# Root, scales and split of the third weight package placed in other attention units, two filler matmuls left out

**Profiler page.** One profiled execution on the slowest core, in us unless ns is written; L12 is line 12 of the kernel. 1 busy time (PEld: TensorE's weight loads), 2 busy tenths in 40 slices (PEclk: granted clock), 3 DMA queues, 4 the chain that ended last, 5 costly groups with the idle time before them and its releaser, 6 DMA issues.

```text
span 567.9 us, 11516 instructions; the slowest of 8 cores (565.0 to 567.9 us)
## 1 busy us (share of the span) xinstructions
PE 500.9 (88%) x3788; PEld 371.9 (65%) x3788; DVE 431.3 (76%) x1254; ACT 404.2 (71%) x802; POOL 268.0 (47%) x455
## 2 busy tenths in 40 slices
PE   1989878898999999999999999999997979686776
PEld 0467645577868787876887777778785868362224
DVE  3878875978788788788888888876856884736995
ACT  1776768488678668868866865875786745788782
POOL 2103640397378278557838736864681211207001
PEclk9999989899999999999999999999997989969999
DMA  6402011003003000300300100010253000000000
GB/s 178 162 3 112 5 65 48 1 1 113 1 1 109 5 2 0 113 2 1 113 1 1 38 1 2 2 39 2 98 189 132 0 1 1 1 1 1 2 1 18
DMA packets 5755, 22.20 MB, mean 39 GB/s; under 512 B 1216, under 2 KB 2368, under 8 KB 4288
## 3 DMA queue, kind: packets, MB, share of 16 engines
q1 hardware_dynamic: 4992, 20.59, 10.2%
q10 hardware_dynamic: 704, 0.89, 0.6%
HBM read 21.21 MB, written 0.26 MB: 38 GB/s over the span
## 4 chain that ended last, share of the span: by engine, by line
PE 29%; issue 25%; ACT 19%; POOL 8%; DVE 7%; POOLq 4%; ACTq 4%; DVEq 3%
PE pS L910 9%; PE pM L910 8%; PE pO L910 8%; ACT pT_cross L726 5%; POOL nat L476 3%; ACT stage L632 3%; PE pT L1017 3%; ACT xp L666 2%; POOL qk L486 2%; ACTq L669 2%; ACT nat L604 2%; POOL rstd_n L465 1%; DVEq L1495 1%; ACT qk L604 1%; DVE bnst_k L1472 1%
## 5 line engine op out<-in xcount | busy, mean ns | idle before, releaser
L910 PE MATMUL pO<-pT_cross,v 128*128 128x256 f32 (+3 forms) x442 | 93.5, 362 | 0.0
L476 POOL TENSOR_SCALAR nat<-nat,minus_n,rstd_n 128x128 f32<-128x128 f32 x174 | 90.5, 534 | 3.9 <-issue 3.9
L910 PEld LDWEIGHTS pO<-pT_cross,v 128*128 128x128 f32 (+1 forms) x442 | 76.3, 191 | 8.0
L910 PE MATMUL pS<-kx,qk 128*128 128x512 f16 (+1 forms) x384 | 72.3, 339 | 4.6 <-ACT xp L666 3.6
L604 ACT ACTIVATE nat<-pM,gsp 128x256 f32<-128x256 f32 (+1 forms) x82 | 36.2, 462 | 43.8 <-PE pM L910 42.0
L1017 PE MATMUL pT<-ident,xp 128*128 128x128 f32 (+1 forms) x480 | 66.0, 277 | 0.5 <-ACT xT_space L604 0.5
L1494 DVE TENSOR_REDUCE mx<-pS 128x1 f32<-128x1601 f32 x32 | 58.1, 1814 | 7.5 <-PE pS L910 7.4
L910 PEld LDWEIGHTS pS<-kx,qk 128*128 128x128 f16 x384 | 35.0, 99 | 42.1 <-issue 4.8
L666 ACT ACTIVATE xp<-pS,nmx,expscale 128x1601 f32<-128x1601 f32 x32 | 54.0, 1688 | 10.8 <-DVE nmx L1365 10.7
L910 PE MATMUL pM<-w16m,ctx_space 128*128 128x256 f16 (+1 forms) x456 | 56.8, 273 | 1.4 <-ACT v L604 1.1
L1017 PEld LDWEIGHTS pT<-ident,xp 128*128 128x128 f32 (+1 forms) x480 | 55.6, 143 | 3.5 <-ACT xT_space L604 0.9
(11 more groups left out here) (312 smaller groups left out, 1130.5 us busy)
## 6 DMA issues: line engine op xcount, KB each, us to landing
wraw<-wg SPq DMA_DIRECT2D x8, 1024.0 KB, 5.9
wraw<-wp SPq DMA_DIRECT2D x8, 512.0 KB, 6.9
nat<-factors SPq DMA_DIRECT2D x1, 2048.0 KB, 8.8
nat<-ctx_t SPq DMA_DIRECT2D x2, 800.5 KB, 8.7
w16m<-wsyn SPq DMA_DIRECT2D x1, 1024.0 KB, 6.9
w16m<-wout SPq DMA_DIRECT2D x1, 1024.0 KB, 9.5
stage<-w_small ACTq DMA_DIRECT2D x1, 512.0 KB, 10.6
wraw<-w_small SPq DMA_DIRECT2D x2, 256.0 KB, 10.2
```

The costliest lines, as they stand in the source:

```text
L476: i = pool.tensor_scalar(rows_[:, r, :], rows_[:, r, :], minus_n[:, r:r + 1], rstd_n[:, r:r + 1], ALU.add, ALU.mult)
L910: i = pe.matmul(o, a, b, start=first and n == 0, stop=last and n == len(pairs) - 1, skip_group_check=lax)
```

**Starting point.**

| | before |
|---|---|
| median of 3 runs | 570.7 us (569.51 to 603.98) |
| profiled execution, its own time | 569.73 us |
| its span, slowest core (7) | 567.9 us |
| busy: TensorE / VectorE / ScalarE / GpSimd | 500.9 / 431.3 / 404.2 / 268.0 us |

**Reference program.**

```python
q = _ln(_fp8_linear_pertensor(ln_out, wq, wq_scale, q_in_scale).reshape(b, s, g, hpg, d), qln_w, qln_b)
k = _ln(_fp8_linear_pertensor(ln_out, wk, wk_scale, k_in_scale).reshape(b, s, g, d), kln_w, kln_b)
v = _fp8_linear_pertensor(ln_out, wv, wv_scale, v_in_scale).reshape(b, s, g, d)
core = _gqa(q, k, v).reshape(b, s, nh * d)                # over the 256 tokens themselves
qx = _ln(_fp8_linear_pertensor(ln_out, wqx, wqx_scale, qx_in_scale).reshape(b, s, g, hpg, d), qxln_w, qxln_b)
kx, vx = jnp.split(jnp.einsum('bsi,oi->bso', cond, w_kv_x), 2, axis=-1)
kx = _ln(kx.reshape(b, sc, g, d), kxln_w, kxln_b)
xout = _gqa(qx, kx, vx.reshape(b, sc, g, d)).reshape(b, s, nh * d)   # over 1601 context rows
catq = _div_clamp_fp8(jnp.concatenate([core, xout], axis=-1), proj_smooth)
return jnp.einsum('bsi,oi->bso', catq, wproj) * (proj_in_scale * proj_w_scale)
```

**Patch.** In the first group, the root and the scales of package 2 are computed in unit 2 and no longer in unit 1; the maxima of its squares stay in unit 1. Its pieces go to unit 3 (0 and 2) and unit 4 (1 and 3) and no longer to units 1 (0), 2 (1) and 4 (2 and 3). In unit 2 the two filler matmuls are left out. Later groups are as before.

```diff
@@ -47,6 +47,7 @@
 VALUES = 3
 PIECES = 4
 SPLIT_AT = [[], [0], [1], [], [2, 3]]
+FIRST_SPLIT_AT = [[], [], [], [0, 2], [1, 3]]
 TINY = 1e-30
 HALF_BIAS = 127 << 22
 LH, LD, LF = 16, 16, 64
@@ -1261,7 +1262,7 @@
                 outputs(U, 1)
                 if U == STEPS - 2:
                     output_tile(2, 0)
-                if U in (0, 2):
+                if U == 0:
                     stay_busy(2, pT[1][:], t_free[1])
                 if r in (3, 4):
                     turn(U - 1, 1)
@@ -1753,10 +1754,11 @@
                     take_turned(U - 1, 1)
                 if U == 1:
                     weight_top(2, pM[:, 0:3], m_free)
+                if U == 2:
                     weight_root()
                     package_scales(2)
                 if G < LAST:
-                    for piece in SPLIT_AT[r]:
+                    for piece in SPLIT_AT[r] if G else FIRST_SPLIT_AT[r]:
                         split_weights(G + 2, piece)
                 if 1 <= r <= 3 and more and U != 1:
                     statistics(r - 1)
```

**After the run.** Run time went up by 0.94%.

The changed kernel is slower by 0.94%: the ratio to the kernel before is 1.0094, with a 95% interval of 1.0076 to 1.0112. It took 575.08 and 575.77 us, against 569.51, 570.01 and 570.7 us. The profiled execution took 575.08 us, its slowest core (core 1 now) has a span of 573.3 us, and the mean of the eight cores' spans went from 566.4 to 570.6 us.

The account below looks back on a forecast made before the run. The prediction took VectorE and TensorE to alternate as the bound in the first group, VectorE's work being only moved. Its terms, -2.2 +2.9 +1.6 = +2.3 us on VectorE, 0 to 1 reaching the end, gave 571.0 us, range 568.0 to 573.8.

Parts of the forecast that it names:

- The gain in units 1 and 2: VectorE, first group: unit 2's maxima 3.4 us earlier; unit 3's about 2.2 us earlier, after TensorE's half clock.
- Half clock behind the missing fillers: TensorE, unit 2: the next real matmuls meet the half clock the dropped fillers had absorbed, about 1.7 us.
- The work leaving unit 1: VectorE, unit 1: 5.2 us go out, 2.76 of root and scales and 2.54 of piece 0.
- The price of unit 3: VectorE, unit 3: pieces 0 and 2 add about 3.7 us against 2.0 us idle, mostly unusable; +2.9 us in the sum.
- The price of unit 4: VectorE, unit 4: trading piece 2 for piece 1 adds 2 us against 0.5 us idle; +1.6 us in the sum.
- my sum: VectorE, up to unit 5's maxima: -2.2 +2.9 +1.6 = +2.3 us, the pieces priced by their rates.
- only 0 to 1 us of the delay reach the end: Of VectorE's +2.3 us at unit 5's maxima, 0 to 1 us lengthen the whole kernel.
- The hiding: Unit 5: ScalarE takes the exponentials only at 135.53, without having waited, so some 2 us of the maxima's delay are hidden.
- The strongest case for the other side: Units 3 and 4: the pieces fall into idle gaps and the 2.2 us are kept, giving 568.5 us; no separate chance given.

**Why the prediction was wrong.**

The changed kernel took 575.08 and 575.77 us, where 571.0 us was forecast with a range of 568.0 to 573.8. The measured ratio is 1.0094, a loss of about 5.4 us. Below, late and early are counted from unit 1's row maxima on the slowest core of each kernel, so that the start of that unit, which the change doesn't touch, drops out.

**The main cause.** Pieces 0 and 2 of the split, put into unit 3, keep VectorE for 4.73 us in front of unit 4's row maxima. These start at 126.20 us, 3.9 us after their scores are done, and ScalarE stands idle 3.87 us for them. With those two pieces left out and nothing else changed, unit 3 fell from 12.2-12.4 us back to 8.2-8.3, and the stretch from unit 1's to unit 6's maxima to 48.1 and 50.2 us on two cores, where the changed kernel has 52.6 to 53.6 and the kernel before 49.1 to 49.8. In the mean of the eight cores this stretch grew by 3.7 us: units 1 and 2 gave 2.7 us, unit 3 cost 4.5 us, units 4 and 5 together cost 1.9 us.

**The gain in units 1 and 2: right.** I forecast unit 2's maxima 3.4 us earlier, and unit 3's 2.2 us earlier after a stretch at half clock. Unit 2's came 4.1 us earlier (7.76 against 11.90) and unit 3's 2.8 us earlier (20.95 against 23.76), 3.3 and 2.7 us in the mean of the eight cores. Half clock behind the missing fillers came on five of eight cores, so as a rule for every core it was too much. (The work leaving unit 1, written as 5.2 us, is 2.76 + 2.54 = 5.3; nothing hangs on it.)

**The price of unit 3: right in kind, too small.** I said 2.9 us net, from 3.7 us of split; unit 3 grew by 4.2 us (7.97 to 12.18), the two pieces taking 4.73 us. Piece 2 had taken 1.20 us before (127.87 to 129.07) and took 2.19 us here.

**The price of unit 4: too small.** I said 1.6 us. Unit 4 grew by 3.0 us; its pieces took 6.82 us (131.03 to 137.85) against 3.64 before, for piece 1 went from 3.34 us in unit 2 to 4.43 us here, beside GpSimd. All four pieces together took 11.55 us instead of 9.52, for the same work; my sum had moved them at their old rates.

**The step that failed: that only 0 to 1 us of the delay reach the end.** My sum had unit 5's maxima 2.3 us late, and some 2 us of that hidden, as ScalarE takes unit 5's exponentials later anyway. Measured, unit 5's maxima came 4.4 us late (44.78 against 40.39), unit 5's exponentials 3.2 us late (47.60 against 44.41) and unit 6's maxima 3.5 us late. So 2.1 us are prices set too low, as above, and only 0.9 to 1.2 us were hidden.

The hiding failed because that slack belongs to unit 5's maxima alone. ScalarE's, GpSimd's and TensorE's work of unit 4 follows from unit 4's exponentials, and those waited for unit 4's maxima, so the delay set in one unit earlier and moved with the work: unit 4's exponentials came 1.4 us late (35.25 against 33.88). Another 1.8 us arose behind them: from unit 4's maxima to unit 5's exponentials it was 14.47 us instead of 12.68. Two things lay there that I had put at nothing. TensorE, having waited 1.95 us, ran at half clock, and unit 5's scores took 2.77 us instead of 1.47; and the longer split ran beside GpSimd. Either was enough: with the pieces of unit 4 left out, at half clock, that distance was 14.31 us, and with the pieces of unit 3 left out, at full clock but with ScalarE waiting 1.65 us for GpSimd, 14.44. I had looked for the slack at the end of the moved work and not at each unit's maxima on the way. That unit 5's maxima were not the point is shown by leaving the pieces of unit 4 out: VectorE then idled 5.35 us, the stretch from unit 1's to unit 6's maxima stayed at 52.3 to 53.3 us, and the kernel took 575.2 us.

**The strongest case for the other side, 568.5 us,** took the pieces to fall into idle gaps of VectorE in units 3 and 4. They did not: in unit 3 1.25 us of the 1.95 us of idle time lay ahead of the end of the exponentials, behind which the split stands in VectorE's order, and after the change 1.41 us were still idle there.

**What the slowest core adds.** Of the 5.4 us, 3.5 arose on the profiled cores between unit 1's and unit 6's maxima (3.7 in the mean of all eight). The other 1.9 us are a later start of unit 1's maxima on the core that happens to be slowest after, while the mean start of the eight is the same in both kernels (91.28 and 91.34 us). Why the slowest core's span lies 2.7 us over the mean of the eight after and 1.5 us before isn't settled; the fillers that are missing in unit 2 are part of it at most, for with them put back and nothing else changed the stretch came to between 52.1 and 52.6 us on six cores where it had spread from 52.6 to 53.6.

**A place that cost less.** With root and scales still moved and the fillers still out, piece 1 back in unit 2, pieces 2 and 3 back in unit 4 and only piece 0 in unit 3, the stretch took 50.6 to 52.3 us on four cores, and one execution took 570.9 us, which can't be told from the kernel before.

**What to carry to other kernels.**

When work is moved along an engine that keeps program order, look for the slack at every hand-over that follows in the new place, not at the last one: here one free stretch in front of unit 2's maxima was bought with 4.7 us in front of unit 4's. An idle gap in an engine's timeline takes work only if the work may stand ahead of it in the order. Price a moved block with the neighbours that it will have, and expect that a stall may be followed by a stretch of half clock on TensorE.

**What the runs showed of the hardware that I had not expected.**

The same VectorE instructions take longer in some places than in others. The low part of piece 1 over 1024 columns took 1.28 us in unit 2 and 1.69 us in unit 4; GpSimd's two operations that make a low part of the queries beside it took 1.78 us after, 2.25 and 2.44 us on two cores with the split of unit 3 left out, and 1.30 us where VectorE did nothing beside it. On those two cores the low part of piece 1 took 1.31 and 1.69 us, so GpSimd alone lost on the first, and both lost on the second and in the changed kernel. The Trainium skill, "SBUF — State Buffer", section "SBUF: two separate sides", says that VectorE operations with two SBUF inputs and GpSimd operations that read SBUF take a shared pair of ports one at a time, the other one standing still; the traces agree in kind, as both operations named here are of those sorts and took longer beside each other.

The same wait had two outcomes on TensorE. In the changed kernel it stood 2.51 us in unit 2 on core 1 and on core 7 alike; the next twelve matmuls took 2.17 us on core 1, part of them at half clock (1.2 GHz), and 1.48 us at full clock on core 7. Unit 2 took 12.92 to 13.19 us on five cores and 11.59 or 11.60 on three. With the fillers put back the wait was 0.79 us on core 2 and unit 2 took 11.6 us on all six cores compared. The Trainium skill, "TensorE: Matmul & The Clock Gate", section "What's actually happening", says that the activity window runs freely and doesn't start anew with the kernel. That would let equal waits fall differently, but no run here shows the window itself.
